# A reordered tail in an attention pooling kernel, with the normalisation of finished rounds on ScalarE and GpSimd

### Which function is being tuned?

```python
scores = jnp.einsum('bld,d->bl', padded_embeddings, w_att) + b_att[0]      # (512, 200)
mask = jnp.arange(L)[None, :] < lengths[:, None]
scores = jnp.where(mask, scores, -jnp.inf)
attn = jax.nn.softmax(scores, axis=-1)
pooled = jnp.einsum('bld,bl->bd', padded_embeddings, attn)                 # (512, 128)
mu = jnp.mean(pooled, axis=-1, keepdims=True)
var = jnp.var(pooled, axis=-1, keepdims=True)
normed = (pooled - mu) * jax.lax.rsqrt(var + LN_EPS)
return normed * ln_gamma + ln_beta
```

### What does the change do?

The loads of every last-round tile are cut into rows 0 to 11 and 12 to 24 (before, the last but one tile alone was). GpSimd multiplies its six rows of the last tile in two parts instead of one, and spreads tile 29 ahead of them. A spread waits for one more tile to be summed. ScalarE copies the partial sums of tiles 26 and 27 ahead of the last tile's rows, and takes the last exponential ahead of the copy for tiles 28 and 29. For a finished round VectorE no longer copies the variance and centres the rows; ScalarE keeps both moments and the raw rows. At the end VectorE makes a shift (minus the mean over the deviation), ScalarE scales and shifts the three finished rounds, and GpSimd multiplies by gamma and adds beta. TensorE's program sums three tiles behind its step, in the same order as before.

```diff
-    LAST_POOL_PARTS = ((3, 9),)
+    LAST_POOL_PARTS = ((3, 6), (6, 9))
...
     def is_late(g, i):
-        return isinstance(g, int) and tile(g, i) == LAST - 1
+        return g == LAST_ROUND if isinstance(g, int) else i >= SLOTS
...
@@ sync
-            sp.wait_ge(result_ready, LAST_ROUND)
+            sp.wait_ge(result_ready, 1)
             sp.dma_start(out_rounds[:, 0:LAST_ROUND, :], result[:, 0:LAST_ROUND, :]).then_inc(out_written, 16)
-            sp.wait_ge(result_ready, ROUNDS)
+            sp.wait_ge(end_result_ready, 1)
...
@@ gpsimd
-                if since(g, i, BUFS):
-                    pool.wait_ge(tiles_summed, tile(g, i) - BUFS + 1)
+                if since(g, i, BUFS - 1):
+                    pool.wait_ge(tiles_summed, tile(g, i) - BUFS + 2)
...
-                if is_late(g, i) or is_last(g, i):
+                if isinstance(g, int) and tile(g, i) == LAST - 1:
                     spread(g, i - 2)
+                    spread(g, i - 1)
...
             spread(LAST_ROUND, SLOTS - 2)
+            done = slice(0, LAST_ROUND)
+            pool.wait_ge(normed_ready, LAST_ROUND)
+            pool.tensor_tensor(scaled[:, done, :], normed[:, done, :],
+                               gamma_rep.unsqueeze(1).to_broadcast([P, LAST_ROUND, D]), ALU.mult).then_inc(scaled_ready, 1)
+            pool.wait_ge(scaled_ready, 1)
+            pool.tensor_tensor(result[:, done, :], scaled[:, done, :],
+                               beta_rep.unsqueeze(1).to_broadcast([P, LAST_ROUND, D]), ALU.add).then_inc(result_ready, 1)
...
@@ scalar
-            def copy_raw(g):
-                act.wait_ge(stats_ready, g + 1)
+            def keep_round(g):
+                act.wait_ge(mean_var_ready, g + 1)
+                act.copy(of_round(moments_kept, g), mean_var[:, :]).then_inc(moments_kept_ready, 1)
                 act.copy(of_round(raw, g), raw_ps[:, 0:D]).then_inc(raw_copied, 1)
...
             def step(g, i):
+                if is_last(g, i):
+                    copy_partial(g, i - 5)
...
-                if since(g, i, SLOTS) and i % SLOTS == 4:
-                    copy_raw(g + i // SLOTS - 1)
+                if since(g, i, SLOTS) and i % SLOTS == 5:
+                    keep_round(g + i // SLOTS - 1)
...
             each_tile(act, step)
-            copy_partial(LAST_ROUND, SLOTS - 6)
+            exponentials(LAST_ROUND, SLOTS - 1, LAST_PAIR + 1)
             copy_partial(LAST_ROUND, SLOTS - 4)
-            exponentials(LAST_ROUND, SLOTS - 1, LAST_PAIR + 1)
...
             for g in range(LAST_ROUND):
                 deviation(g)
             square_z(LAST_ROUND)
+            act.wait_ge(shift_ready, 1)
+            for g in range(LAST_ROUND):
+                act.wait_ge(raw_copied, g + 1)
+                act.activation(normed[:, g, :], raw[:, g, :], ACT.Identity, bias=shift[:, g:g + 1],
+                               scale=rstd[:, g:g + 1]).then_inc(normed_ready, 1)
             copy_partial(LAST_ROUND, SLOTS - 2)
             deviation(LAST_ROUND)
...
@@ vector
-                if in_rounds and s == 5:
-                    dve.tensor_copy(var[:, bass.ds(done, 1)], mean_var[:, 1:2]).then_inc(var_ready, 1)
-                    dve.wait_ge(raw_copied, done + 1)
-                    centre(done, of_round(raw, done), gamma_ps)
...
             reciprocals(0, LAST_ROUND)
-            for g in range(LAST_ROUND):
-                normalise(g)
+            dve.wait_ge(rstd_ready, 1)
+            dve.scalar_tensor_tensor(shift[:, :], moments_kept[:, 0:LAST_ROUND, 0], -1.0, rstd[:, 0:LAST_ROUND],
+                                     ALU.mult, ALU.mult).then_inc(shift_ready, 1)
```

More of the change, by code:

```diff
@@ L134, in attention_pool_layernorm @@
         mean_var = sb("mean_var", [P, 2])
-        var = sb("var", [P, ROUNDS])
+        moments_kept = sb("moments_kept", [P, ROUNDS, 2])
         eps_z2 = sb("eps_z2", [P, ROUNDS])
@@ L138, in attention_pool_layernorm @@
         rstd = sb("rstd", [P, ROUNDS])
+        shift = sb("shift", [P, LAST_ROUND])
+        normed = sb("normed", [P, LAST_ROUND, D])
         scaled = sb("scaled", [P, ROUNDS, D])
@@ L145, in attention_pool_layernorm @@
         vec_ps = psum("vec_ps", [P, 512])
-        w_ps, gamma_ps = vec_ps[:, 0:D], vec_ps[:, D:2 * D]
+        w_ps = vec_ps[:, 0:D]
         penalty = psum("penalty", [P, 2 * 512])[:, :].rearrange("p (t j) -> p t j", t=TILES)[:, :, 0:ROWS]
@@ L169, in attention_pool_layernorm @@
         x_first_landed = [sem(f"x_first_landed{k}") for k in range(1, len(FIRST_LOADS))]
-        x_late_landed = [sem(f"x_late_landed{k}") for k in range(1, len(LATE_LOADS))]
+        x_rest_landed = [sem(f"x_rest_landed{s}") for s in range(SLOTS - 1)]
         x_end_landed = [sem(f"x_end_landed{k}") for k in range(1, len(LAST_LOADS))]
@@ L173, in attention_pool_layernorm @@
         penalty_ready = sem("penalty_ready")
-        gamma_ps_ready = sem("gamma_ps_ready")
         dve_scores = sem("dve_scores")
@@ L197, in attention_pool_layernorm @@
         rstd_ready = sem("rstd_ready")
-        var_ready = sem("var_ready")
+        moments_kept_ready = sem("moments_kept_ready")
+        shift_ready = sem("shift_ready")
+        normed_ready = sem("normed_ready")
         scaled_ready = sem("scaled_ready")
+        end_scaled_ready = sem("end_scaled_ready")
         result_ready = sem("result_ready")
+        end_result_ready = sem("end_result_ready")
         out_written = sem("out_written")
@@ L209, in landed_of @@
                 return x_landed[i % SLOTS]
-            return (x_first_landed if is_first(g, i) else x_late_landed if is_late(g, i) else x_end_landed)[k - 1]
+            return (x_first_landed[k - 1] if is_first(g, i) else x_end_landed[k - 1] if is_last(g, i) else
+                    x_rest_landed[i % SLOTS])
         def wait_landed(eng, g, i, k):
-            eng.wait_ge(landed_of(g, i, k), 16 * (g + i // SLOTS + 1) if k == 0 else 16)
+            if k == 0:
+                eng.wait_ge(landed_of(g, i, k), 16 * (g + i // SLOTS + 1))
+            elif isinstance(g, int):
+                eng.wait_ge(landed_of(g, i, k), 16)
+            else:
+                eng.wait_ge(landed_of(g, i, k), 16 * (g // (LAST_ROUND - 1) + 1))
         def of_round(buf, g):
@@ L223, in load @@
                 s = i % SLOTS
-                for k, (lo, hi) in enumerate(loads_of(g, i)):
+                for k, (lo, hi) in enumerate(loads_of(g, i) if isinstance(g, int) else LOADS):
                     sp.dma_start(xs[s][:, lo:hi, :].rearrange("p j d -> p (j d)"),
@@ L387, in deviation @@
                 else:
-                    act.wait_ge(var_ready, g + 1)
-                    variance = var[:, g:g + 1]
+                    act.wait_ge(moments_kept_ready, g + 1)
+                    variance = moments_kept[:, g, 1:2]
                 act.activation(std[:, g:g + 1], variance, ACT.Sqrt,
@@ L400, in _ @@
         def _(pe):
+            for i in range(HEAD):
+                pe.sem_inc(x_rest_landed[i], 16)
             pe.wait_ge(ones_made, 1)
@@ L449, in fold_groups, with sum_up @@
                           start=True, stop=True).then_inc(raw_summed, 1)
-            def step(g, i):
+            def sum_up(g, i):
                 if is_last(g, i):
@@ L458, in step @@
                     fold_groups(g, i - 2)
+            def step(g, i):
+                if since(g, i, 3):
+                    sum_up(g, i - 3)
             each_tile(pe, step)
+            for i in range(SLOTS - 3, SLOTS):
+                sum_up(LAST_ROUND, i)
             fold_groups(LAST_ROUND, SLOTS - 2)
@@ L479, in find_padding @@
                                   ALU.is_ge).then_inc(is_pad_ready, 1)
-                dve.wait_ge(rest_rep_ready, 1)
-                dve.tensor_copy(gamma_ps, gamma_rep).then_inc(gamma_ps_ready, 1)
             def score_rows(g, i, lo, hi):
@@ L536, in moments @@
                 dve.bn_aggr(mean_var[:, :], stats[:, :]).then_inc(mean_var_ready, 1)
[L538 to L541, removed]
             def reciprocals(lo, hi):
@@ L545, in reciprocals @@
                 dve.reciprocal(rstd[:, lo:hi], std[:, lo:hi]).then_inc(rstd_ready, 1)
[L547 to L551, removed]
             dve.memset(ones[:, :], 1.0).then_inc(ones_made, 1)
@@ L578, in step @@
                     moments(done)
-                    dve.wait_ge(mean_var_ready, done + 1)
                 score_rows(g, i, last_row, last_row + 1)
@@ L591, in step @@
                     dve.wait_ge(penalty_ready, 1)
-                    dve.wait_ge(gamma_ps_ready, 1)
                     dve.wait_ge(zeros_written, 1)
@@ L617, in _ @@
             moments(g)
-            dve.wait_ge(scaled_ready, LAST_ROUND)
-            centre(g, raw_ps[:, 0:D], gamma_rep)
+            dve.wait_ge(mean_var_ready, ROUNDS)
+            dve.scalar_tensor_tensor(scaled[:, g, :], raw_ps[:, 0:D], mean_var[:, 0:1], gamma_rep,
+                                     ALU.subtract, ALU.mult).then_inc(end_scaled_ready, 1)
             reciprocals(g, ROUNDS)
```

(5 more changed lines are left out.)

### What does the profiler show before the change?

The page is one execution under the profiler, slowest core; times in us unless marked ns, Lnnn a source line. Parts: engine busy times, 40 slices in busy tenths (PEclk is TensorE's granted clock), DMA queues, the critical chain, the costliest instruction groups (busy, mean ns, idle before and its releaser), DMA issues.

```text
span 143.8 us, 5804 instructions
## 1 busy us (share of the span) xinstructions
PE 68.2 (47%) x1704; PEld 58.1 (40%) x1704; DVE 125.4 (87%) x1146; ACT 105.3 (73%) x666; POOL 116.8 (81%) x110
## 2 busy tenths in 40 slices
PE   3050005842458544419544446585443445859590
PEld 2020004631447444307444444574333334748570
DVE  1479998969999698899999898999999989999744
ACT  2375676986878488967878787979888787976470
POOL 7617669969999699699999999999999999999200
PEclk9999999999965899995999998579999996599999
DMA  4999999999999999999999999999999999930002
GB/s 105 427 431 424 430 419 435 420 424 420 435 423 413 426 418 430 418 423 427 424 421 427 418 427 431 424 424 431 424 431 420 435 413 413 404 123 3 0 5 73
DMA packets 6088, 52.89 MB, mean 368 GB/s; under 512 B 693, under 2 KB 1336, under 8 KB 2360
## 3 DMA queue, kind: packets, MB, share of 16 engines
q1 hardware_dynamic: 6016, 52.69, 88.0%
q10 hardware_dynamic: 56, 0.00, 0.0%
HBM read 52.43 MB, written 0.26 MB: 367 GB/s over the span
## 4 chain that ended last, share of the span: by engine, by line
DMA 42%; POOL 18%; ACT 11%; issue 10%; DVE 8%; PE 6%; SPq 2%; POOLq 0%; DVEq 0%; ACTq 0%
DMA x_slot<-r_padded_embeddings_dram 42%; POOL pool_prods L281 13%; ACT pool_prods L321 8%; PE partial_ps L428 6%; POOL weights L291 5%; DVE dve_prods L491 5%; SPq L225 2%; ACT probs L330 2%; ACT L390 1%; DVE result L550 1%; DVE scores L491 1%; ACT std L390 0%; DVE stats L533 0%; DVE scaled L540 0%; DVE rstd L545 0%
## 5 line engine op out<-in xcount | busy, mean ns | idle before, releaser
L491 DVE CUSTOM_DVE_ANT_0 dve_prods<-x_slot,vec_ps 128x128 f32<-128x128 f32 x515 | 113.8, 280 | 10.4 <-DMA x_slot<-r_padded_embeddings_dram 9.6
L321 ACT ACTIVATE pool_prods<-pool_prods 128x128 f32<-128x128 f32 x285 | 84.1, 297 | 27.6 <-POOL pool_prods L281 27.6
L281 POOL TENSOR_TENSOR pool_prods<-x_slot,w_rep 128x640 f32<-128x640 f32 (+2 forms) x63 | 88.3, 1423 | 16.3 <-DMA x_slot<-r_padded_embeddings_dram 16.0
L428 PE MATMUL partial_ps<-x_slot,weights 128*32 128x128 f32 x1600 | 63.1, 301 | 62.1 <-POOL weights L291 62.1
L428 PEld LDWEIGHTS partial_ps<-x_slot,weights 128*32 128x32 f32 x1600 | 52.7, 120 | 70.4 <-POOL weights L291 67.2
L321 ACT ACTIVATION_READ_ACCUMULATOR pool_prods<-pool_prods 128x1 f32 x285 | 53.5, 188 | 0.0
L491 DVE DVE_READ_ACCUMULATOR2_ANT scores<- 128x1 f32 x515 | 42.7, 83 | 0.0
L291 POOL TENSOR_TENSOR weights<-probs,sel 128x400 f32<-128x400 f32 x31 | 27.0, 870 | 1.6 <-ACT probs L330 1.5
L330 ACT ACTIVATE probs<-masked,neg_max 128x25 f32<-128x25 f32 x32 | 9.7, 303 | 0.2
L448 PE MATMUL raw_ps<-partial,fold 128*32 128x128 f32 x32 | 7.2, 311 | 2.3 <-ACT partial L345 2.3
L330 ACT ACTIVATION_READ_ACCUMULATOR probs<-masked,neg_max 128x1 f32 x32 | 6.0, 187 | 0.0
(11 more groups left out here) (45 smaller groups left out, 24.7 us busy)
## 6 DMA issues: line engine op xcount, KB each, us to landing
x_slot<-r_padded_embeddings_dram SPq DMA_DIRECT2D x29, 1600.0 KB, 13.7
x_slot<-r_padded_embeddings_dram SPq DMA_DIRECT2D x3, 512.0 KB, 6.0
x_slot<-r_padded_embeddings_dram SPq DMA_DIRECT2D x2, 576.0 KB, 8.2
x_slot<-r_padded_embeddings_dram SPq DMA_DIRECT2D x1, 832.0 KB, 13.4
x_slot<-r_padded_embeddings_dram SPq DMA_DIRECT2D x1, 768.0 KB, 11.7
x_slot<-r_padded_embeddings_dram SPq DMA_DIRECT2D x1, 320.0 KB, 12.5
x_slot<-r_padded_embeddings_dram SPq DMA_DIRECT2D x1, 192.0 KB, 12.5
out_dram<-result SPq DMA_DIRECT2D x1, 192.0 KB, 2.1
```

What stands on the lines that cost most here:

```text
L281: pool.tensor_tensor(pool_prods[:, i % 2, lo - POOL_FIRST:hi - POOL_FIRST, :], xs[i % SLOTS][:, lo:hi, :], w_rep[:, :].unsqueeze(1).to_bro ...
L321: done = act.activation(prods, prods, ACT.Copy, accum_out=scores[:, i % BUFS, j:j + 1])
L428: done = pe.matmul(into[PB * q:PB * (q + 1), 0:D], weights[:, b, j, :], xs[i % SLOTS][:, j, :], start=(m < GROUPS), stop=(m >= 2 * ROWS - ...
L491: done = dve.tensor_tensor_reduce(dve_prods[:, i % 2, n, :], xs[i % SLOTS][:, j, :], w_ps, 1.0, 0.0, ALU.mult, ALU.add, scores[:, i % BUFS ...
```

### How long did it take before?

| what | before |
|---|---|
| time, median of 3 runs | 145.43 us (145.37 to 145.54) |
| time of the profiled execution | 145.48 us |
| its span | 143.8 us |
| TensorE busy | 68.2 us (47%) |
| VectorE busy | 125.4 us (87%) |
| ScalarE busy | 105.3 us (73%) |
| GpSimd busy | 116.8 us (81%) |
| read from HBM | 52.43 MB, 367 GB/s over the span |
| mean granted TensorE clock | 0.915 |

### What was expected?

VectorE was taken to pace the last round, with two about equally long branches after it; of 1.6 us gained by the exponential, 0.4 was kept at the last partial copy. Forecast 145.15 us, 8 in 10 between 144.6 and 145.7.

### Faster or slower?

The edit cost 0.67% of the run time.

The changed kernel takes 146.48 us (146.39 to 146.64, 4 runs) against 145.49 us for the kernel before in the same session (145.37 to 145.73). The ratio is 1.0067, with a 95% interval from 1.0050 to 1.0085: it is slower by about 1 us. The profiled execution took 146.46 us, its span is 144.7 us against 143.8.

The account below looks back on a forecast made before the run.

Parts of the forecast that it names:

- this new chain: Exponential to last partial copy: moved copy adds 0.25 us, reciprocal and shift about 0.5, three scaled copies about 0.27 each.
- the gain on VectorE: VectorE in the last round: at most 0.41 us from early rows plus 0.35 from dropped centring, together about 0.7 us.
- the GpSimd branch: Kernel end: GpSimd's product and sum, then a 2.1 us store, ending about 0.2 to 0.4 us before the old end.
- The step that the prediction got right: Tail: a copy waiting for TensorE delayed the last exponential (136.86, maximum at 135.87); reordered, it starts near 135.2.
- TensorE too was out of the way: Before the tail: the other ordering parts take ScalarE's late copies off TensorE's path, so TensorE finishes before it is needed.
- The scaled copies: ScalarE after the roots: three of about 0.27 us each ahead of the last partial copy, which starts near 139.1.
- GpSimd's two operations: Kernel end, finished rounds: product and sum at 0.87 us each, from a row of 400 elements.
- The named way to a slower kernel: Seven more, smaller loads slow the stream, VectorE gains nothing, GpSimd closes at 145.8 us; slower had chance 0.19.

### Why was the prediction wrong?

**The main cause.** The kernel became about 1 us slower because the normalisation of the three finished rounds was moved from VectorE, which did it in 0.88 us behind the reciprocal, to a chain of a shift (0.16 us), three scaled copies on ScalarE (1.26) and two GpSimd operations (0.99 each), all of it behind the square roots and ahead of the first store. With that part alone put back the kernel took 144.56 us, against 146.48 with the whole change and 145.52 before. So the rest of the change, the order of the tail with the split loads, gains about 1 us, and the moved normalisation loses 1.9. The forecast was 145.15 us, slightly faster than before: the step that failed is the length of this new chain, and with it the gain on VectorE that was to pay for it.

**What closes the kernel: the branch was seen, its length was not.** The prediction named the GpSimd branch as equally long as the last round's, and let it end 0.2 to 0.4 us ahead of the old end. It ended with the first store issued at 142.13 us, when the second store of the kernel before had gone at 141.81, and the second store had to follow at 142.59. The last round's own rows came late as well, at 142.25 against 141.78, but that did not decide the time: with ScalarE's last partial copy put ahead of the scaled copies the last round's rows were ready about 0.9 us before the first store was issued, and the time stayed at 146.35 us; with GpSimd's addition then left out as well it fell by 1.08 us to 145.27. So GpSimd's branch, with the first store and the second behind it, sets the end of the kernel.

**The gain on VectorE was too large in the sum.** The prediction gave 0.7 us: 0.41 for rows that need not wait for a whole tile, and 0.35 for the centring of finished rounds, which left VectorE's loop. The last maximum started only 0.24 us earlier (135.42 against 135.66). VectorE waited again: 0.47 us for the second part of tile 28, and 0.34 for that of tile 30, where it had not waited before. The second part of tile 28 came at 118.84 us, when the whole tile had come at 118.35 in the kernel before; so the three rows done early put VectorE only 0.14 us ahead at that point (its fourth row started at 118.84 against 118.98). Of the 0.49 us by which the data came later, 0.12 were there at tile 20 already (87.76 against 87.64), and 0.37 arose after it. The wait for tile 30 then took up what the centring gave back. Work taken from an engine that then waits for a load is not time gained: with the normalisation back on VectorE, and so the centring, the way from tile 28's arrival to the last exponential was only 0.09 us longer.

A second limit stood close behind, which the prediction did not name. VectorE can mask the last scores only when ScalarE has summed GpSimd's rows of the last tile, and the last of these sums ended at 134.29 us, 0.13 before VectorE's own last score (134.42). So a faster VectorE would have gained little more: with the last round's loads whole again, VectorE's last score ended at 134.15, it waited 0.29 us for ScalarE, and the exponential started at 135.71. In the changed kernel the exponential was due near 135.2 and started at 135.72, half a microsecond that both branches carry to the end.

**The step that the prediction got right** is that the last exponential was held by a copy in front of it: it started 0.09 us after the maximum was ready (135.63), where it had stood 0.99 behind it. TensorE too was out of the way: with the last copy of partial sums put ahead of the scaled copies, ScalarE made it at 138.47 us, against 139.53 in the kernel before.

**The scaled copies were taken for plain ones.** The prediction took 0.27 us each from a copy of a 128 x 128 tile. They are 0.48 us each in the trace and follow each other at 0.39 (from 138.70 to the next copy at 139.87 there are three): 1.17 instead of 0.81. The last partial copy was due near 139.1 and started at 139.87. The Trainium skill, ScalarE: Activation LUTs, section What ACT_TABLE_LOAD costs, gives an activation with immediate scale and bias 186 ns plus 0.833 ns for each element of the row, 93 ns more for each operand with one value per partition, and an overlap of 93 ns back to back. An estimate by that page, for 128 elements and two such operands, is 0.479 us each at a pitch of 0.386; the trace agrees, with 0.478 and 0.39.

**GpSimd's two operations were a little short as well:** 0.87 us by a row of 400 elements, measured 0.99 for 384 each, with 0.08 between them, 2.06 for 1.74. By the prediction's terms GpSimd would have ended near 140.9 us; it ended at 142.10, 1.2 later. The late exponential makes up 0.5 of it, the scaled copies 0.5 (1.34 from the start of the first to GpSimd's start, for 0.81) and GpSimd 0.3; the stretch from the exponential to the scaled copies gave 0.2 back (2.98 for 3.14). So a branch that was to end 0.2 to 0.4 us ahead of the old end issued its store 0.3 behind the old last store, and the last round's store another 0.46 behind that.

**The named way to a slower kernel had half of the mechanism.** It blamed the smaller loads, with VectorE gaining nothing and GpSimd closing. The smaller loads did slow the stream, by 0.4 us between the arrivals of tiles 20 and 28 (31.08 to 31.12 us in four kernels with the last round's tiles in parts, 30.71 in two with them whole up to tile 29), and GpSimd did close. But the last exponential still started 1.14 us earlier than before, and with the loads whole again the kernel took 146.67 us: the loads were not what made it slower.

### What carries over to other kernels?

Work moved off a busy engine costs nothing only where the engine that takes it has slack before the end; here the three rounds' last step could not start before the roots, and two engines in series took 3.4 us (138.70 to 142.10) where VectorE, which had centred these rows in its loop, had 0.88 us left to do. Before pricing such a move, write the new chain from its last input to the end, with the form of each instruction, and look at what stands behind it in program order, such as a second store on the same queue. And before counting a relief, look for the next load and the next result of another engine that the relieved engine will meet: the time is only gained if they are there.

### What did the runs show of the hardware?

VectorE's last operation grows when GpSimd works beside it. In the kernel before and with the normalisation put back it takes 0.35 us. In the changed kernel it starts inside a GpSimd operation (141.11 to 142.10) and takes 0.51, ending at 142.25; with ScalarE's last partial copy put ahead of the scaled copies, it starts inside one that ends at 141.27 and takes 0.80, ending at 141.43; with GpSimd's addition left out as well it takes 0.80 again, ending 0.15 after GpSimd's. In all three it ends 0.15 or 0.16 us after GpSimd does, whenever it began. The operation that subtracts the mean, two before it on VectorE, overlaps a GpSimd operation in the changed kernel and keeps its 0.35; one of its inputs is in PSUM, while the last one reads two tiles in SBUF.

```profile
141.16 0.35 DVE L642 SCALAR_TENSOR_TENSOR scaled<-raw_ps,mean_var,rest_rep 128x128 f32<-128x128 f32 x1
```

The Trainium skill, SBUF — State Buffer, section Who interferes with whom, says that the port pair which the two engines share is an exclusive lock, that a VectorE instruction with two SBUF inputs contends with a GpSimd instruction that reads SBUF, and that with at most one SBUF input there is no contention outside the two-port modes. The traces agree: 0.35 for the operation with one input in PSUM, 0.51 and 0.80 for the one with two in SBUF, which in no trace ended before GpSimd's; it ended 0.15 or 0.16 us after it, not its own whole 0.35. The longer operation added 0.16 us to the last round in the changed kernel, which was hidden behind the first store.
